# Last layer of a four-layer kernel: high and low halves of the tokens in one stationary operand

**Profile.** One profiled execution on the slowest core, in us unless ns is written; L12 is line 12 of the kernel. 1 busy time (PEld: TensorE's weight loads), 2 busy tenths in 40 slices (PEclk: granted clock), 3 DMA queues, 4 the chain that ended last, 5 costly groups with the idle time before them and its releaser, 6 DMA issues. The chain is left out here.

```text
span 1256.6 us, 27888 instructions
## 1 busy us (share of the span) xinstructions
PE 1202.6 (96%) x8180; PEld 1059.2 (84%) x8180; DVE 885.7 (70%) x1352; ACT 708.9 (56%) x1185; POOL 483.0 (38%) x780
## 2 busy tenths in 40 slices
PE   6969999999999999999999999699998999999898
PEld 6958888888888888888888888499998999999787
DVE  6846677667767676777676767467777898888575
ACT  2445555555555555555555555356665776766453
POOL 5532343234323333333343232313223567677222
PEclk8989999999999999999999999899998999999999
DMA  5122444444444444444444444346774455543122
GB/s 145 63 101 78 160 164 157 161 165 165 156 158 165 146 149 160 153 147 155 164 165 156 159 167 160 111 154 214 208 226 142 152 179 182 179 165 123 27 51 66
DMA packets 57123, 185.30 MB, mean 147 GB/s; under 512 B 6368, under 2 KB 29152, under 8 KB 57056
## 3 DMA queue, kind: packets, MB, share of 16 engines
q1 hardware_dynamic: 57056, 184.45, 43.8%
HBM read 177.09 MB, written 7.34 MB: 147 GB/s over the span
## 5 line engine op out<-in xcount | busy, mean ns | idle before, releaser
L665 PE MATMUL bank<-xg,whl 128*128 128x256 f32 (+1 forms) x896 | 288.2, 322 | 22.5 <-POOL xg L1359 10.5
L667 PE MATMUL bank<-xg,whl 128*128 128x256 f32 (+1 forms) x896 | 286.5, 320 | 0.0
L666 PE MATMUL bank<-xg,whl 128*128 128x256 f32 (+1 forms) x896 | 286.2, 319 | 0.0
L665 PE MATMUL bank<-ahl,whl 128*128 128x256 f32 (+1 forms) x608 | 207.6, 341 | 7.8 <-DVE ahl L483 5.0
L665 PEld LDWEIGHTS bank<-xg,whl 128*128 128x128 f32 x896 | 170.6, 190 | 38.4 <-POOL xg L1359 10.7
L667 PE MATMUL bank<-ahl,whl 128*128 128x256 f32 (+1 forms) x608 | 201.9, 332 | 0.0
L666 PE MATMUL bank<-ahl,whl 128*128 128x256 f32 (+1 forms) x608 | 201.6, 332 | 0.0
L666 PEld LDWEIGHTS bank<-xg,whl 128*128 128x128 f32 x896 | 170.8, 191 | 13.2
L667 PEld LDWEIGHTS bank<-xg,whl 128*128 128x128 f32 x896 | 170.5, 190 | 13.1
L1047 ACT ACTIVATE ahl<-bank 128x512 fp32r<-128x512 f32 x136 | 81.6, 600 | 156.7 <-DVE bank L1129 156.7
L884 POOL TENSOR_TENSOR acc<-acc,y 128x128 f32 x168 | 104.6, 623 | 154.2 <-DVE y L1176 58.2
(11 more groups left out here) (191 smaller groups left out, 2642.4 us busy)
## 6 DMA issues: line engine op xcount, KB each, us to landing
raw<-in_w SPq DMA_DIRECT2D x208, 768.0 KB, 4.5
acc<-in_x SPq DMA_DIRECT2D x8, 512.0 KB, 3.7
parts<-w_parts SPq DMA_DIRECT2D x16, 256.0 KB, 6.0
out<-gel SPq DMA_DIRECT2D x24, 128.0 KB, 2.4
stage<-in_weight SPq DMA_DIRECT2D x16, 128.0 KB, 4.0
stage<-in_mask SPq DMA_DIRECT2D x16, 128.0 KB, 4.1
w_parts<-stage SPq DMA_DIRECT2D x32, 64.0 KB, 3.6
w_parts<-last SPq DMA_DIRECT2D x16, 64.0 KB, 3.7
```

Of the source, the lines that this page charges most:

```text
L665: mm(out, w_lo, x_hi, start=start, stop=False, **kw)
L666: mm(out, w_hi, x_lo, start=False, stop=False, **kw)
L667: return mm(out, w_hi, x_hi, start=False, stop=stop, **kw)
```

**Timings so far.**

| what | value |
|---|---|
| time, median of 3 | 1256.75 us (1256.43 to 1258.09) |
| profiled execution: time, and its span in the profile | 1258.39 us, 1256.6 us |
| mean granted TensorE clock | 0.982 |
| last layer in the trace | 1174.1 us (first tile copy) to the end of the span |
| busy in 1200 to 1220 us | PE 19.86, DVE 13.75, ACT 9.77, POOL 5.12 us |
| ACT, 128x512 bank to fp32r | 597 ns each |
| ACT, 128x256 from a bank (a layer before) | 472 ns each |
| ACT, token tile 128x512, high part | 622 to 649 ns |
| POOL, token tile 128x512, low part | 1263 to 1292 ns |
| DVE, 64x512 result plus bias | 674 ns each |

**Computes.**

```python
def _L3_cond_ref(x, y, weight, mask, bias):
    masked_w = weight * mask[None, :, :]
    w_bot = jnp.einsum('bg,got->bot', y, masked_w)
    return jnp.einsum('bnt,bot->bno', x, w_bot) + bias
...
x = x + _L0_cond_ref(...)
x = x + _L1_cond_ref(...)
x = x + _L2_cond_ref(...)
x = x + _L3_cond_ref(x, cond_8, L3_cond_weight, L3_cond_mask, L3_cond_bias)
```

**Change tried.** The high and the low part of a batch's 64 tokens lie side by side, so that both are one stationary operand of 128 columns. TensorE multiplies it by the low and by the high part of the weights: two matmuls in place of three for each batch and k, with the product low x low added. Rows 0 to 63 of the result bank then hold the high tokens' part and rows 64 to 127 the low tokens' part. ScalarE copies the upper rows to the upper rows of the staging buffer, VectorE adds them to the lower rows, both one pair late, and GpSimd adds the bias in place, two pairs late, behind the low part of a token tile where one is due. In the last group VectorE adds the bias of the odd pairs itself. The new layout makes the copy and the subtraction of a token tile two instructions of 128x256 in place of one of 128x512.

```diff
@@ -1653,6 +1653,9 @@
     s_p = sem("s_p")
     s_bias3 = sem("s_bias3")
     s_o = sem("s_o")
+    s_upper = sem("s_upper")
+    s_biased = sem("s_biased")
+    s_self = sem("s_self3")
     s_out = [sem(f"s_out_{u}") for u in range(2)]
     s_out_last = sem("s_out_last")
     before_last = (NG - 1) * GB // 2
@@ -1667,24 +1670,37 @@
             ms = range(2 * p + 2, min(2 * p + 4, NBK))
         return 8 * g + p, 4 * g + p // 2, ms
 
-    def tokens(ap):
-        return ap.rearrange("p k (b t) -> p k b t", b=BLK)
+    xs = xg[:, :, :, :].rearrange("p u c t -> p u (c t)").rearrange(
+        "p u (k b h t) -> p u k b h t", k=KD, b=BLK, h=2)
 
     def tile_lo(eng, tile, u, done):
 
         eng.wait_ge(s_xhi, tile + 1)
-        eng.tensor_tensor(tokens(xg[:, u, KD:, :]), acc[:, ds(tile * BLK, BLK), :, :]
-                          .rearrange("p b k t -> p k b t"),
-                          tokens(xg[:, u, 0:KD, :].bitcast(F32)), ALU.subtract).then_inc(done, 1)
-
-    def staged(pair):
+        for k in range(KD):
+            m = eng.tensor_tensor(xs[:, u, k, :, 1, :], acc[:, ds(tile * BLK, BLK), k, :],
+                                  xs[:, u, k, :, 0, :].bitcast(F32), ALU.subtract)
+        m.then_inc(done, 1)
+
+    def half(pair, rows):
 
         if isinstance(pair, int) and pair >= before_last:
             at = (pair - before_last) * 2 * CH
-            ap = mem["parts"][0:TOK, at:at + 2 * CH].bitcast(F32)
+            ap = mem["parts"][rows, at:at + 2 * CH].bitcast(F32)
         else:
-            ap = gel[0:TOK, pair % 2, :]
+            ap = gel[rows, pair % 2, :]
         return ap.rearrange("p (b o) -> p b o", b=2)
+
+    def by_self(pair):
+        return isinstance(pair, int) and pair >= before_last and pair % 2 == 1
+
+    def bias_rows(rows):
+        return bias3_b[rows, :].unsqueeze(1).broadcast_to([TOK, 2, D])
+
+    def staged(pair):
+        return half(pair, slice(0, TOK))
+
+    def upper(pair):
+        return half(pair, slice(TOK, P))
 
     with nc.Block() as block:
         @block.tensor
@@ -1707,15 +1723,15 @@
                         pe.wait_ge(s_xlo if tile else s_xlo0, max(tile, 1))
                     wait(pe, s_o, pair - 3)
                     for b in range(2):
-                        at = ((q % 2) * 2 + b) * TOK
+                        at = (q % 2) * 2 + b
                         w = [wbot(mem, g)[:, 2 * p + b, h, :] for h in range(2)]
                         if ms:
                             pe.wait_ge(s_blo, g * NBK + ms[b] - 3)
                         for k in range(KD):
-                            m = split3(mm, ps_o[q][0:TOK, b * D:(b + 1) * D],
-                                       xg[:, u, k, at:at + TOK], xg[:, u, KD + k, at:at + TOK],
-                                       w[0][:, k * D:(k + 1) * D], w[1][:, k * D:(k + 1) * D],
-                                       start=k == 0, stop=k == KD - 1)
+                            x = xs[:, u, k, at, :, :].rearrange("p h t -> p (h t)")
+                            for h in (1, 0):
+                                m = mm(ps_o[q][:, b * D:(b + 1) * D], x, w[h][:, k * D:(k + 1) * D],
+                                       start=k == 0 and h == 1, stop=k == KD - 1 and h == 0)
                             if b == 1 and k == KD - 1:
                                 m.then_inc(s_p, 1)
                             if ms:
@@ -1728,8 +1744,17 @@
         def _(se):
             def tile_hi(tile, u):
                 wait(se, s_p, 2 * tile - 2)
-                se.activation(tokens(xg[:, u, 0:KD, :]), acc[:, ds(tile * BLK, BLK), :, :]
-                              .rearrange("p b k t -> p k b t"), ACT.Copy).then_inc(s_xhi, 1)
+                for k in range(KD):
+                    m = se.activation(xs[:, u, k, :, 0, :], acc[:, ds(tile * BLK, BLK), k, :], ACT.Copy)
+                m.then_inc(s_xhi, 1)
+
+            def upper_out(pair):
+
+                se.wait_ge(s_p, pair + 1)
+                if pair < before_last:
+                    wait(se, s_o, pair - 1)
+                se.activation(upper(pair), ps_o[pair % 4][TOK:, :].rearrange("p (b o) -> p b o", b=2),
+                              ACT.Copy).then_inc(s_upper, 1)
 
             def hi(g, m, e):
                 se.wait_ge(s_b, (g - 1) * NBK + m + 1)
@@ -1739,21 +1764,33 @@
 
             for g in range(NG):
                 for p in range(GB // 2):
-                    _, tile, ms = pair_of(g, p)
+                    pair, tile, ms = pair_of(g, p)
                     if p == 0:
                         wait(se, s_p, 8 * g)
                     for m in ms:
                         hi(g + 1, m, m % 4)
                     if p % 2 == 0 and tile + 1 < NB // BLK:
                         tile_hi(tile + 1, (tile + 1) % 2)
+                    if pair > 0:
+                        upper_out(pair - 1)
+            upper_out(NB // 2 - 1)
 
         @block.gpsimd
         def _(pool):
 
-            tile_lo(pool, 1, 1, s_xlo)
-            with pool.Fori(1, NB // BLK // 2) as i:
-                for u in range(2):
-                    tile_lo(pool, 2 * i + u, u, s_xlo)
+            def add_bias(pair):
+
+                pool.wait_ge(s_o, pair + 1)
+                pool.tensor_tensor(staged(pair), staged(pair),
+                                   bias_rows(slice(0, TOK)), ALU.add).then_inc(s_biased, 1)
+
+            pool.wait_ge(s_bias3, 16)
+            for pair in range(NB // 2):
+                if pair % 2 == 0 and pair // 2 + 1 < NB // BLK:
+                    tile_lo(pool, pair // 2 + 1, (pair // 2 + 1) % 2, s_xlo)
+                if pair > 1 and not by_self(pair - 2):
+                    add_bias(pair - 2)
+            add_bias(NB // 2 - 2)
 
         @block.vector
         def _(dve):
@@ -1762,28 +1799,41 @@
                 nc.vector.tensor_tensor(mixed(mem, g, m, 1), built(ps_b[e]), mixed(mem, g, m, 0).bitcast(F32),
                                         ALU.subtract).then_inc(s_blo, 1)
 
+            def sum_out(pair):
+
+                dve.wait_ge(s_upper, pair + 1)
+                if pair < before_last:
+                    wait(dve, s_out[pair % 2], 16 * (pair // 2))
+                if by_self(pair):
+                    if pair == before_last + 1:
+                        dve.wait_ge(s_bias3, 16)
+                    nc.vector.tensor_tensor(upper(pair), upper(pair), bias_rows(slice(TOK, P)), ALU.add)\
+                        .then_inc(s_self, 1)
+                    dve.wait_ge(s_self, (pair - before_last) // 2 + 1)
+                nc.vector.tensor_tensor(staged(pair), ps_o[pair % 4][0:TOK, :].rearrange("p (b o) -> p b o", b=2),
+                                        upper(pair), ALU.add).then_inc(s_o, 1)
+
             tile_lo(nc.vector, 0, 0, s_xlo0)
             for g in range(NG):
                 for p in range(GB // 2):
                     pair, _, ms = pair_of(g, p)
                     for m in ms:
                         lo(g + 1, m, m % 4)
-                    if pair == 0:
-                        dve.wait_ge(s_bias3, 16)
-                    dve.wait_ge(s_p, pair + 1)
-                    if g < NG - 1:
-                        wait(dve, s_out[p % 2], 16 * (pair // 2))
-                    nc.vector.tensor_tensor(
-                        staged(pair),
-                        ps_o[p % 4][0:TOK, :].rearrange("p (b o) -> p b o", b=2),
-                        bias3_b[0:TOK, :].unsqueeze(1).broadcast_to([TOK, 2, D]), ALU.add).then_inc(s_o, 1)
+                    if pair > 0:
+                        sum_out(pair - 1)
+            sum_out(NB // 2 - 1)
 
         @block.sync
         def _(sp):
             sp.dma_start(bias3_b[:, :], bias3).then_inc(s_bias3, 16)
 
             def store(pair, src, done):
-                sp.wait_ge(s_o, pair + 1)
+                if by_self(pair):
+                    sp.wait_ge(s_o, pair + 1)
+                elif isinstance(pair, int) and pair >= before_last:
+                    sp.wait_ge(s_biased, before_last + (pair - before_last) // 2 + 1)
+                else:
+                    sp.wait_ge(s_biased, pair + 1)
                 sp.dma_start(out_tok[ds(pair * 2, 2), :, :].rearrange("b t o -> t b o"), src).then_inc(done, 16)
 
             with sp.Fori(0, before_last // 2) as i:
```

**Outcome.** New time over old: 1.0137, so slower.

The changed kernel takes 1274.67 us (median; 1273.88 to 1276.64) against 1257.42 us of the kernel before in the same session (1256.43 to 1259.54). The ratio is 1.0137, 95% interval 1.0119 to 1.0156: slower by 1.4%, 17 us. The forecast was 1256.5 us. Ratios are taken over undisturbed runs only, so they can differ a little from the quotient of two medians.

The account below looks back on a forecast made before the run. Nearly full TensorE, held every second pair by the tile's chain of waits, was taken as the bound. Group savings less last-group, tail and first-tile costs gave about minus 1 us, with 0.7 allowed for stores: 1256.5 us, range 1251.5 to 1261.5.

Parts of the forecast that it names:

- the first three groups at 1.7 us less: Last layer: two groups save 1.3 us each, the third 0.1; first tile costs 0.3 more, store wait 0.7.
- the last one at 1.5 us more: Last group: plus 1.0 us for GpSimd's work, minus 0.9 for the last two pairs, plus 1.4 in the tail.
- ring term: Last layer: tile low part, bias add, store, sum, low part end 8.8 us after an even pair; 0.7 us allowed.
- the rival: Store chain sets the pace in all three groups, each gaining some 2 us of waits: 1262 us; slower given 0.30.
- the tile chain: Last layer, even pair's last build through bank copy, tile high part, GpSimd's low part to TensorE: 2.64 us becomes about 3.35.
- one bias add per tile: Last group: GpSimd's low part and bias add (1.7 and 1.3) take about 3.1 us against 2.8 per two pairs: plus 1.0.
- The matmul term: Last layer: 128 matmuls of 0.12 us removed, 15 us if TensorE alone counted; pair with builds from 2.53 to 2.07 us.

**Why the prediction was wrong.**

**The main cause.** The bias add moved to GpSimd put that engine's in-order queue between VectorE's sum and the store. With two staging buffers this closes a ring: last build of an even pair, bank copy, tile high part, tile low part, bias add, store, sum, weights' low part, a pair three or four further on. In the changed kernel VectorE waits 26.0 us in all for stores, and TensorE 11.6 us for VectorE, in five places. Four staging buffers in place of two bring the time from 1274.67 to 1258.14 us and the first three groups from 76.3 to 62.8 us. The same bias adds put into the old kernel alone cost it 0.6% (1267.53 us), without the new products and without ScalarE's copy of the upper rows. By its terms the forecast had the first three groups at 1.7 us less and the last one at 1.5 us more; measured were 10 us more and nearly 7 us more.

**The forecast's ring term failed.** The prediction saw this ring and named it as the strongest way to slower. But in its sum it put the ring's end at "some 8.8 us after an even pair, just when the fourth pair after it should start", and allowed 0.7 us. What the ring cost the first three groups is 13.5 us, and the rival, at 1262 us, had about 6 for it. Three things were wrong.

First, the pair that the ring holds. It was compared with the fourth pair after an even pair only. At the start of a group it is the third pair after the even one that waits: four banks of weights are built together before the group's first pair, and the second pair already needs the low part of the first of them, which VectorE takes right behind the sum that waits for the store. With four buffers that pair starts 4.7 us after the builds of the even pair (1194.43 to 1199.14), and the ring gets there after 8.1 us. This is 3.3 us of idle TensorE at each of two places, 6.6 of the 11.6 us, and the forecast had no term for it. The bias adds in the old kernel alone confirm it: TensorE waits for VectorE's result at just these two pairs.

Second, both sides of the comparison that it did make. The ring up to the fourth pair measured 9.6, 9.9 and 9.3 us, since the stores in it took 3.5 to 4.1 us to land, where 2.4, the median, was used. And the fourth pair was due earlier, after 8.0 us (1183.51 to 1191.51 with four buffers): the tile chain is 2.78 us and not the predicted 3.35, and the two pairs after it took 5.2 us and not 5.4. This makes 5.0 us of idle TensorE in three places.

Third, **the clock was not in the sum.** Stretches of the kernel after around the first of the long waits (columns: us, busy time and instructions of PE, PEld, DVE, ACT and POOL, granted TensorE clock, DMA share, GB/s):

```profile
1200.00:1202.40 2.40, 0.00 (x0) 0.00 (x0) 1.46 (x3) 0.01 (x1) 2.00 (x3) 0.96 0.37 85
1202.40:1204.00 1.60, 1.54 (x12) 1.45 (x12) 1.60 (x3) 0.00 (x0) 0.54 (x1) 0.50 0.01 5
1204.00:1206.00 2.00, 2.00 (x22) 1.83 (x20) 1.40 (x3) 0.60 (x1) 1.09 (x1) 0.50 0.32 74
```

After a wait of 3.3 us the granted clock is 0.50, the lower of the two levels (1.2 GHz), till about 1209 us. Two products and eight build matmuls take 1.04 us there (0.59 + 0.45) against 0.57 at full clock; six such steps lose 2.8 us. The wait alone does not settle it: an equal one, from 1227.8 to 1231.1 us, left the granted clock at 1.00. Why the one and not the other stayed open. The sum is 11.6 us of waits and about 3 us of clock; against the execution with four buffers 1.2 us go off again, because that one ran longer at the lower clock in its first pairs (8.4 us and not 7.2 from the first start to the end of the third pair).

**The last group was wrong by the number of bias adds.** The forecast gave it one bias add per tile, plus 1.5 us in all for the group and its tail. It takes 21.6 us against 14.9, and still 19.6 when the ring is open. The adds of the four pairs before it come two pairs late, so eight bias adds and three tile low parts go through GpSimd while TensorE has only 1.9 us of products per tile. Without any bias add, VectorE's own too, the group takes 14.2 us. How much of the rest is the queue itself, and how much the adds of the two engines that slow each other (below), was not measured apart.

**The matmul term was too large.** The forecast took 0.12 us for each product, so 0.46 us less per pair with builds. Among the bf16 builds two products of 128 stationary columns take 0.32 us where three of 64 took 0.39, and a pair takes 2.27 us where it took 2.52: 0.25 saved and not 0.46. Away from the builds the 0.12 held (16 products in a row in 2.13 us). The two halves of the tile's low part on GpSimd take 1.42 us together, not 1.7, and ScalarE's two 0.72, not 0.82, so the tile chain grew by 0.14 us instead of 0.7. That these two errors nearly cancel is luck: with the ring open the first three groups gained 3.4 us, about the 2.7 that was forecast for them.

**What to carry to other kernels.**

When a step moves to another engine, follow the buffer it works in, not only the engine's load: that engine's in-order queue is now part of the buffer's round trip, and whatever stands ahead in the queue with it. Compare the round trip with the time at which each operation behind it is due, and look for the earliest of them, not for the one at the regular distance: here an irregular place in the order, the start of a group, was hit hardest. Where the two estimates come out equal, as here with 8.8 us on both sides, a small error in either decides, and each has to come from its own rows. A step made late also carries its work into the next stage, which may have no room for it.

**What the hardware showed that was not expected.**

VectorE and GpSimd hold each other up, but only in some pairs of operations. Kernel after, last group (start us, us, operation):

```profile
1255.87 0.68 DVE L1813 TENSOR_TENSOR gel<-bank,gel 64x512 f32<-64x512 f32 x1 [0.53 <-DMA out<-gel]
1257.17 1.99 DVE L1810 TENSOR_TENSOR parts<-parts,bias_b 64x512 f32<-64x512 f32 x1
1267.19 0.69 DVE L1810 TENSOR_TENSOR parts<-parts,bias_b 64x512 f32<-64x512 f32 x1
```

```profile
1255.42 2.51 POOL L1784 TENSOR_TENSOR gel<-gel,bias_b 64x512 f32<-64x512 f32 x2 [0.81 <-DVE gel L1813]
1257.89 1.85 POOL L1680 TENSOR_TENSOR xg<-acc,xg 128x256 fp32r<-128x256 f32 x2
1267.23 1.76 POOL L1784 TENSOR_TENSOR parts<-parts,bias_b 64x512 f32<-64x512 f32 x1 [1.95 <-DVE parts L1813]
```

VectorE's own bias add, which reads SBUF twice, takes 1.99 us when it starts in the middle of a GpSimd add, and GpSimd's tile low part beside it goes from 1.42 to 1.85 us. When it starts first, at 1267.19, it takes 0.69 us, and the GpSimd add that starts just behind it takes 1.76 in place of 1.27. VectorE's sum, one input of which is a PSUM bank, takes 0.68 us in the middle of a GpSimd add. The Trainium skill ("SBUF — State Buffer", section "SBUF: two separate sides") says that a VectorE operation with two SBUF inputs and a GpSimd operation that reads SBUF exclude each other for a whole instruction; these rows agree.

The landing time of the same 128 KB store is not constant: 2.4 us in the median, up to 3.2 in the kernel before and 4.1 in the changed one, up to 4.2 with four buffers (there with a median of 3.0 over the twelve stores from the two old buffers), and at most 2.9 with the ring alone in the old kernel. What makes it long stayed open.
